# Who sends eight blocks of maxima rows in a forgetting-attention layer: SyncE or GpSimd

### Which function is being tuned?

```python
q, k, v = ...                                            # heads of 8 columns
log_f = jax.nn.log_sigmoid(x @ Wf).transpose(0, 2, 1)
c = jnp.cumsum(log_f, axis=-1)
scores = jnp.einsum('bhid,bhjd->bhij', q, k) * scale
scores = scores + c[..., :, None] - c[..., None, :]
scores = jnp.where(causal, scores, NEG)
attn = jax.nn.softmax(scores, axis=-1)
out = jnp.einsum('bhij,bhjd->bhid', attn, v)
return out.transpose(0, 2, 1, 3).reshape(b, n, d) @ Wo
```

### What was edited?

The sends of all eight blocks are issued by GpSimd between its two norm steps of this layer, each behind the same wait on the block's turn. SP keeps the splits, then issues round 1's stacks and the next layer's weights with no send between them. The DMAs themselves, their sizes and the waits of their readers are the same.

```diff
@@ Forgetting.pool
         net.norm_pool(pool, LN[4] - 1)
+        for b in range(self.BLOCKS):
+            self.send_maxima(pool, b)
         net.norm_pool(pool, LN[4])
@@
-    def send_maxima(self, sp, b):
+    def send_maxima(self, pool, b):
...
-        sp.wait_ge(net["f_unit_read"], self.turns[b] + 1)
+        pool.wait_ge(net["f_unit_read"], self.turns[b] + 1)
         for part in range(3):
-            sp.dma_start(self.qs[r][96 + part:97 + part, g, 4 * s:4 * s + 4, :],
-                         self.mrows[s][4 * part:4 * part + 4, :]).then_inc(net[f"f_mrows{s}"], 16)
+            pool.dma_start(self.qs[r][96 + part:97 + part, g, 4 * s:4 * s + 4, :],
+                           self.mrows[s][4 * part:4 * part + 4, :]).then_inc(net[f"f_mrows{s}"], 16)
@@ block.sync
             for g in range(NG):
                 forget.send_splits(sp, g)
-            for b in range(2):
-                forget.send_maxima(sp, b)
             forget.stack_round1(sp)
-            for b in range(2, 4):
-                forget.send_maxima(sp, b)
             for dst, src in loads5:
                 load(sp, "w5_loaded", dst, src)
-            for b in range(4, forget.BLOCKS):
-                forget.send_maxima(sp, b)
             sp.wait_ge(net["out_ready"], LN[6])
```

### What does the profiler show before the change?

The page is one execution under the profiler, slowest core; times in us unless marked ns, Lnnn a source line. Parts: engine busy times, 40 slices in busy tenths (PEclk is TensorE's granted clock), DMA queues, the critical chain, the costliest instruction groups (busy, mean ns, idle before and its releaser), DMA issues.

```text
span 958.4 us, 11291 instructions; the slowest of 8 cores (953.8 to 958.4 us)
## 1 busy us (share of the span) xinstructions
PE 815.0 (85%) x3930; PEld 419.1 (44%) x3930; DVE 584.7 (61%) x1715; ACT 310.4 (32%) x530; POOL 332.9 (35%) x230
## 2 busy tenths in 40 slices
PE   6889687777869989899999998487998989999953
PEld 3456356555646434344433333233344344344432
DVE  1776689999995664653343335786578433532366
ACT  2343621111110111012433335733644654232323
POOL 0012488888895671732500000000000014434113
PEclk9999988788989999899999998688999989999786
DMA  8102400000000500004000001524400000000200
GB/s 253 34 1 54 140 1 1 1 1 1 1 1 1 189 1 0 1 1 114 1 0 1 0 1 51 106 34 59 149 3 2 1 1 1 0 1 0 88 0 6
DMA packets 15884, 31.14 MB, mean 32 GB/s; under 512 B 4323, under 2 KB 12756, under 8 KB 14420
## 3 DMA queue, kind: packets, MB, share of 16 engines
q1 hardware_dynamic: 15828, 30.42, 11.6%
HBM read 28.52 MB, written 1.70 MB: 32 GB/s over the span
## 4 chain that ended last, share of the span: by engine, by line
PE 58%; DVE 26%; issue 7%; POOL 4%; ACT 3%; DMA 2%; SPq 0%; POOLq 0%; DVEq 0%; ACTq 0%
PE banks L1435 7%; PE banks L1447 6%; DVE late_weights L2021 5%; DVE work L883 5%; PE banks L2174 4%; PE banks L2175 3%; PE banks L1833 3%; PE banks L2218 3%; DVE work L921 3%; PE banks L1809 3%; PE banks L1787 2%; PE banks L615 2%; DVE work L914 2%; PE banks L629 2%; PE banks L1318 2%
## 5 line engine op out<-in xcount | busy, mean ns | idle before, releaser
L236 POOL TENSOR_TENSOR rstd<-variance_eps,constants 128x4 f32<-128x4 f32 (+1 forms) x17 | 16.9, 994 | 385.2 <-DVE variance_eps L220 385.2
L987 POOL TENSOR_TENSOR work<-work 128x1024 f32<-128x1024 f32 x64 | 142.7, 2258 | 7.6 <-ACT work L808 6.5
L2021 DVE TENSOR_REDUCE late_weights<-banks 128x1 f32<-128x512 f32 (+3 forms) x192 | 95.0, 550 | 30.6 <-PE banks L1789 25.2
L1891 ACT ACTIVATE work<-banks 128x1024 f32<-128x1024 f32 (+3 forms) x96 | 74.2, 811 | 73.9 <-PE banks L1811 57.8
L1519 DVE TENSOR_TENSOR work<-work,banks 128x512 f32<-128x512 f32 x60 | 41.2, 687 | 81.4 <-ACT work L1493 81.4
L883 DVE SCALAR_TENSOR_TENSOR work<-banks,work 128x1024 f32<-128x1024 f32 x64 | 76.8, 1211 | 14.6 <-PE banks L694 14.1
L629 PE MATMUL banks<-constants,work 128*128 128x128 f32 x512 | 77.2, 302 | 3.7 <-DVE expert_weights L897 3.6
L694 PE MATMUL banks<-work 128*128 128x512 bf16 x128 | 43.8, 430 | 41.6 <-DVE work L883 40.8
L629 PEld LDWEIGHTS banks<-constants,work 128*128 128x128 f32 x512 | 68.6, 158 | 21.7 <-issue 13.9
L1435 PE MATMUL banks<-xT,expert_weights 128*128 128x512 f32 x136 | 74.0, 629 | 0.0
L1493 ACT ACTIVATE work<-banks,expert_weights 128x512 f32<-128x512 f32 x68 | 46.6, 687 | 83.9 <-PE banks L1435 83.8
(11 more groups left out here) (322 smaller groups left out, 1488.8 us busy)
## 6 DMA issues: line engine op xcount, KB each, us to landing
expert_weights<-in_e_w SPq DMA_DIRECT2D x2, 2176.0 KB
late_weights<-in_t_tw SPq DMA_DIRECT2D x1, 2048.0 KB, 9.5
work<-split_q SPq DMA_DIRECT2D x32, 64.0 KB
expert_weights<-in_t_tw SPq DMA_DIRECT2D x1, 2048.0 KB, 8.5
work<-split_k SPq DMA_DIRECT2D x8, 192.0 KB
expert_weights<-in_e_wg SPq DMA_DIRECT2D x1, 1152.0 KB, 7.3
expert_weights<-in_e_wu SPq DMA_DIRECT2D x1, 1152.0 KB, 9.5
expert_weights<-in_e_wd SPq DMA_DIRECT2D x1, 1152.0 KB, 11.6
```

What stands on the lines that cost most here:

```text
L987: pool.tensor_tensor(out=e, in0=bc(fx[:, h, :], 2, PKEYS), in1=bc(ed[:, PH + h, :], 1, PKEYS), op=ALU.mult).then_inc(net["p_pairs"], 1)
L1891: act.activation(self.e[:, n % 2, 2 * pair:2 * pair + 2, lo:GW], net.pairs[2 + pair][:, :].rearrange("p (q t) -> p q t", q=2)[:, :, lo:GW] ...
L2021: dve.reduce_max(self.m[:, r, 2 * it + half, h:h + 1], bank[:, 0:width], AX.X).then_inc(net["f_unit_read"], 1)
```

### How long did it take before?

| what | value |
|---|---|
| time, median of 3 runs | 962.67 us (962.21 to 977.25) |
| profiled execution: own time, span of its slowest core | 960.17 us, 958.4 us |
| spans of the 8 cores | 953.8 to 958.4 us |
| busy: PE, DVE, ACT, POOL | 815.0, 584.7, 310.4, 332.9 us |
| DMA | 31.14 MB, mean 32 GB/s, one hardware queue carries 30.42 MB |

### Did it help?

The kernel needs nearly the same time, 0.22% less.

The changed kernel takes 959.95 us (median of 22 runs, 957.86 to 1029.42) against 963.06 us; the ratio is 0.9978, with a 95% interval of 0.9967 to 0.9988, which is 1.2 to 3.2 us less. The profiled execution took 959.09 us; its slowest core is core 1 (957.1 us), where it was core 7 before.

What follows compares the result with a forecast made beforehand. The prediction took TensorE and VectorE to bound the kernel in turns. It summed 962.7 - 4.1 (block 2's wait) + 0.5 (late GpSimd sends) = 959.1 us and predicted 959 us, between 955.5 and 963.

Steps and rivals of the forecast that it cites:

- one wait, in front of block 2's scores: TensorE idles 4.07 us before block 2's scores, its maxima rows sent on SP's queue behind round 1's stacks; the change removes this.
- 4.07 us: TensorE's idle time before block 2's scores in the trace before the change; the prediction takes off 4 us for it.
- the whole wait lies on the path: At block 2's scores TensorE and VectorE idle together, so all 4.07 us were claimed to count in the kernel's time.
- Taken away twice over: Block 2's send leaves SP's queue, and the stacks, no longer behind blocks 0 and 1's sends, finish some 13 us earlier.
- 0.5 us for sends from GpSimd that land too late: Added because GpSimd's landing time was unknown; block 3 looked tightest, with 5.2 us from copy to first read.
- Needed much later: The next layer's weights, which come forward on SP's queue with the change, were claimed to be needed much later.
- The rival, sends of 10 us each and a time of some 970 us: GpSimd sends are slow: block 3 loses 5 us, three or four others 2 us each; still within 2%, no separate chance.

### Why the prediction held, and what was off by a factor

The main cause of the 2.1 us gained (ratio 0.9978) is that TensorE no longer waits for block 2's maxima rows, since the round's stacks (the bulk DMAs that load the stacked queries and keys) have left the DMA engines by the time these are sent: on all 16 cores of two profiles their last packet ends 1.4 us or more before. Before, the waits were 0 to 5.7 us, 2.2 us as the mean of 16 cores in two profiles; after, none in 16. With the sends left on GpSimd's queue and the stacks held back to their old time, which delays the next layer's weights behind them as well, the waits came back (3.0 us as the mean) and the time with them (ratio 0.9996, 0.9976 to 1.0015; on the same chip the mean span of the cores was 955.87 us, against 953.81 with the full change, a difference of 2.1 us with a standard error of 0.5, and 955.98 before). The predicted 959 us, with 955.5 to 963 as its range, held the measured 959.95.

- **Where the wait is.** The prediction put the whole effect into one wait, in front of block 2's scores, behind the stacks of round 1. That was right; no other wait of TensorE's matmuls for a DMA in the layer came to more than 0.9 us, before or after.
- **How much it is worth: the term that was mis-sized.** It took off 4.07 us, read on the slowest core of one execution, and thus forecast 3.6 us of gain where 2.1 to 2.7 came. In that profile the slowest core was also the one with the longest wait. The other seven cores had 0 to 2.15 us, and any of them may be the last in the next execution. The mean of the cores, 2.2 us, comes near the gain: the mean span of the eight cores fell from 955.98 to 953.81 us on one chip. It also held that the whole wait lies on the path. Over the 40 cores of the two profiles before, the two after and the one with the stacks held, a straight line gives 1.24 us more between the turns of blocks 2 and 3 for each us waited (standard error 0.13), of which 0.45 (0.16) comes back at the end of the layer: 0.79 (0.23) in all. By that line the 2.2 us are worth some 1.7 us, with an error of 0.5, so that waits and gain agree only so far.
- **"Taken away twice over."** The prediction held that the send gains by leaving SP's queue, and again by the stacks' earlier start. The first half was wrong, or nearly so. With the sends on GpSimd's queue and both stacks and weights held to their old places, the three DMAs of block 2's send, 4 KB each, still took 6.7 to 9.5 us to land, against 1.6 us with the engines idle, and TensorE waited 1.4 us for them as the mean of the cores, against 1.7 and 2.65 us in the two profiles of before. The second half was right: with all sends left on SP and the stacks put behind block 2's send, no core waited there (the time of that run, ratio 0.9985, 0.9967 to 1.0003, does not settle what it is worth, for the stacks then came late for their own readers). The queue of its own is needed for another reason: SP works in program order, so stacks put ahead of the sends on SP hold the first send back. With all sends left on SP and only that order changed, TensorE waited 18 to 23 us, and the kernel took 980.08 us against 961.64.
- **Which send is tight.** The prediction feared for block 3, with 5.2 us from copy to first use, and counted 0.5 us for sends from GpSimd that land too late. Block 3 is sent when all is quiet and lands in 1.6 us. The stacks now meet block 1, whose rows take 8.2 to 10.5 us; with some 11.8 us from copy to first use it is just in time, and one core of eight in each profile waits 0.5 to 0.9 us. As the mean of the cores this is 0.1 us: the 0.5 us stood at the wrong block, and the loss it stood for was smaller.
- **The weights.** "Needed much later" was right for the change as made. Where they were held to block 3's turn, and the stacks to block 1's, with the sends on GpSimd, they started 0.3 us ahead of block 3's rows, every core waited 2.9 to 5.0 us, and the kernel was slower by 0.5% (0.30 to 0.68).
- **The rival, sends of 10 us each and a time of some 970 us.** It came true for one send of eight, that of block 1, which had room for it.

The Trainium skill's page "DMA: Bandwidth & Descriptors", section "Issuing engines are not separate DMA queues", says that DMAs started by the sync, scalar or gpsimd engine run on the same 16 DMA engines, and that issuing from several saves only the time to initiate them. By that rule the sends' own queue would bring next to nothing while the stacks stay where they were, and the measured ratio of 0.9996 (0.9976 to 1.0015) agrees within its interval. The dearer part here was SP's program order with its waits: the 18 us of the run with the stacks ahead of the sends.

What stays open: TensorE's granted clock took back part of the gain late in the layer. From the turn of block 6, the last but one, to the layer's end the mean of the cores is 54.4 and 54.2 us in two profiles of before, and 55.9 and 56.6 us after. Core 1 of the first two profiles, before and then after, in two windows each that begin at the same work (window, us, then busy us and counts of PE, PEld, DVE, ACT, POOL, granted clock, DMA share, GB/s):

```profile
715.70:725.70 10.00, 8.77 (x59) 3.22 (x57) 9.86 (x21) 3.41 (x5) 0.00 (x0) 1.00 0.00 0
725.70:732.70 7.00, 5.62 (x54) 3.10 (x55) 5.13 (x16) 2.66 (x4) 0.00 (x0) 1.00 0.02 4
```

```profile
713.00:723.00 10.00, 8.77 (x59) 3.22 (x57) 9.86 (x21) 3.41 (x5) 0.00 (x0) 1.00 0.00 0
723.00:730.00 7.00, 5.62 (x28) 2.55 (x29) 3.61 (x11) 1.62 (x2) 1.54 (x3) 0.56 0.01 2
```

The work of the first windows is the same to the hundredth, at the full clock; in the next 7 us the clock stays at 1.00 before, and falls to 0.56 after, near the lower of the two levels (1.2 of 2.4 GHz), so half as many matmuls fit. It is not the new kernel's own: a core that did not wait before shows it too. On core 0, which never waited, the copy of block 6's turn and the end of the layer stand 56.0 us apart, before and then after:

```profile
723.45 0.40 DVE L2018 COPY late_weights<-banks 12x512 bf16<-12x512 bf16 x1
...
779.26 0.19 DVE L1360 TENSOR_REDUCE work<-banks 128x4 f32<-128x32 f32 x1 [0.54 <-PE banks L1300]
```

```profile
722.82 0.40 DVE L2018 COPY late_weights<-banks 12x512 bf16<-12x512 bf16 x1
...
778.64 0.19 DVE L1360 TENSOR_REDUCE work<-banks 128x4 f32<-128x32 f32 x1 [0.54 <-PE banks L1300]
```

Over the 40 cores of the five profiles the 24 that waited for a maxima row take 54.0 us for this stretch as the mean, the 16 others 56.7. Why a core that waited more often keeps the full clock 70 us later was not isolated, and the two profiles of each kernel are too few to set it against the timed gain: in them the layer, from block 0's turn on, is only 0.8 us shorter as the mean (161.9 to 161.1), while the spans in the timed runs fell by 2.2.

### What carries over to other kernels?

Read a wait's worth from all cores of a profile, not from its slowest, whose wait is likely to be a long one: here the mean of the cores was half of it and came near to what was gained. When a small transfer is late behind a bulk one, ask first whether the bulk can move to where the small transfers have time to spare; here a second queue did not carry it past the traffic, but freed the bulk from the waits that stood before it in program order. Where two transfers are released by one event, keep the urgent one first in the same queue.

### What was not expected of the hardware?

A small DMA of 4 KB from GpSimd's queue lands in 1.6 to 1.9 us when the DMA engines are idle, in 1.7 to 4.5 us under the end of a 3.4 MB load, and in 6.7 to 10.8 us while the stacks move, although the stacks left the engines partly idle (mean share 0.56 from 653 to 661 us on core 7 of the kernel before, while they moved). Issuing three costs GpSimd 1.54 us. And TensorE's granted clock fell to 0.56 in one execution and stayed at 1.00 in another behind 10 us of identical work.
